# Two-layer graph attention on one core: in layer 2 the block-end steps of passes 2 to 7 stand one unit later on VectorE and ScalarE

## The edit

A third set of places, used from pass 2 on. Pass 1, and what follows the last pass, are as before.

```diff
-STEPS_AT = ((1, ...), (0, 0.5, 1, 1.5, 2.5, 4))
+STEPS_AT = ((1, ...), (0, 0.5, 1, 1.5, 2.5, 4), (1, 1.5, 2, 2.5, 3.5, 5))
...
-SUMS_AT = (2, 1)
-SIGN_LEAD = (1, 2)
+SUMS_AT = (2, 1, 2)
+SIGN_LEAD = (1, 2, 1)
...
         def scalar_unit1(act, p, g):
-            if g == SUMS_AT[1] and p > 0:
-                lead = SIGN_LEAD[1]
+            late = 1 if p == 1 else 2
+            if g == SUMS_AT[late] and p > 0:
+                lead = SIGN_LEAD[late]
                 scalar_signs1(act, p, g, 0, lead)
                 scalar_low1(act, p - 1, 0)
                 scalar_signs1(act, p, g, lead, lead + 1)
...
             def pass1(p):
-                at, earlier = STEPS_AT[1], (block_of(p - 1), head_of(p - 1))
+                at, earlier = STEPS_AT[1 if p == 1 else 2], (block_of(p - 1), head_of(p - 1))
```

More of the change, by code:

```diff
@@ L34 @@
 LOGIT = 30.0
-STEPS_AT = ((1, 1.5, 2, 2.5, 3, 4, 4.5, 5, 5.5, 6.5, 7), (0, 0.5, 1, 1.5, 2.5, 4))
+STEPS_AT = ((1, 1.5, 2, 2.5, 3, 4, 4.5, 5, 5.5, 6.5, 7), (0, 0.5, 1, 1.5, 2.5, 4), (1, 1.5, 2, 2.5, 3.5, 5))
 ALL = (1, 2, 3, 4, 5, 6, 7)
```

## The program it belongs to

```python
h = jnp.maximum(_layernorm(x, axis=-1), 0.0)
W1h, W2h, W3h = ((h @ W.T + b).reshape(n, HEADS, C) for W, b in ...)
s1 = jnp.einsum('nhc,hc->nh', W1h, a1)
s2 = jnp.einsum('nhc,hc->nh', W2h, a2)
e = jax.nn.leaky_relu(s1[:, None, :] + s2[None, :, :], ALPHA)
e = jnp.where(adj[:, :, None] == 1, e, NEG)
att = jax.nn.softmax(e, axis=1)
h_prime = jnp.einsum('ijh,jhc->ihc', att, W3h)
x = x + h_prime.reshape(n, HEADS * C)
```

## The kernel as it stood

| what | value |
|---|---|
| time, median of 3 runs | 569.52 us (568.75 to 571.42) |
| profiled execution: its own time, its span | 569.02 us, 567.2 us |
| busy, share of the span: TensorE, VectorE, ScalarE | 92%, 87%, 76% |
| TensorE busy from 465.30 to 496.60 us (one pass) | 30.45 of 31.30 us |
| VectorE and ScalarE busy in the same stretch | 26.96 and 27.24 us |
| mean of L407 and of L411 (the two masks of a unit) | 1218 to 1219 ns, 1218 to 1220 ns |
| mean of L396 (VectorE's sign tile) and of L300 (ScalarE's) | 742 ns, 1134 ns |
| duration of L506 and of L518 | 604 to 605 ns, 693 to 701 ns |
| passes 1 to 7 on TensorE | 336 to 560 us |

### One profiled run, no edit

One profiled execution on the slowest core, in us unless ns is written; L12 is line 12 of the kernel. 1 busy time (PEld: TensorE's weight loads), 2 busy tenths in 40 slices (PEclk: granted clock), 3 DMA queues, 4 the chain that ended last, 5 costly groups with the idle time before them and its releaser, 6 DMA issues.

```text
span 567.2 us, 16146 instructions
## 1 busy us (share of the span) xinstructions
PE 522.1 (92%) x6482; PEld 480.1 (85%) x6482; DVE 496.1 (87%) x922; ACT 431.8 (76%) x605; POOL 22.2 (4%) x20
## 2 busy tenths in 40 slices
PE   5769999999999999999865999999899999999994
PEld 4548888888888888888765998989899999999994
DVE  3799999899999999998589989999898969798893
ACT  0779995868686777773349999799898979798860
POOL 1300001010101010101000000000000000000000
PEclk9989999999999999999976999999999999999999
DMA  8898499999999999995217453534442280918310
GB/s 272 295 372 271 150 362 385 355 374 364 368 350 388 366 378 360 360 343 187 95 39 235 140 187 115 189 109 155 144 150 77 51 305 3 333 41 264 111 39 21
DMA packets 73424, 129.10 MB, mean 228 GB/s; under 512 B 6616, under 2 KB 14488, under 8 KB 73368
## 3 DMA queue, kind: packets, MB, share of 16 engines
q1 hardware_dynamic: 68632, 125.95, 63.8%
q10 hardware_dynamic: 4736, 2.36, 1.5%
HBM read 109.38 MB, written 18.91 MB: 226 GB/s over the span
## 4 chain that ended last, share of the span: by engine, by line
PE 70%; DVE 13%; ACT 6%; issue 5%; DVEq 0%; ACTq 0%
PE banks L459 35%; PE banks L430 35%; ACT sign L267 3%; DVE mask L407 3%; DVE mask L411 2%; ACT vals L1097 1%; ACT xy L802 1%; DVE acc L526 1%; ACT tb L506 1%; DVE edge L349 1%; DVE vals L1371 1%; DVE raw L780 1%; DVE comb_fix L532 0%; DVE xy L788 0%; DVE sign L396 0%
## 5 line engine op out<-in xcount | busy, mean ns | idle before, releaser
L430 PE MATMUL banks<-xy,mask 128*128 128x130 f16 x4096 | 246.8, 220 | 8.2 <-DVE mask L411 8.1
L430 PEld LDWEIGHTS banks<-xy,mask 128*128 128x128 fp8e4 x4096 | 243.3, 98 | 10.1 <-DVE mask L411 8.5
L459 PE MATMUL banks<-xy,mask 128*128 128x258 f16 x2048 | 231.5, 274 | 5.4 <-DVE mask L367 4.4
L459 PEld LDWEIGHTS banks<-xy,mask 128*128 128x128 fp8e4 x2048 | 199.6, 98 | 36.5 <-issue 6.2
L300 ACT ACTIVATE sign<-edge,nfc 128x1024 int8<-128x1024 f32 x201 | 212.0, 1134 | 8.5 <-DMA edge<-f_rows 8.5
L267 ACT ACTIVATE sign<-f1bc,nfc 128x512 int8 (+1 forms) x256 | 160.6, 718 | 1.1 <-DVE flag L715 1.1
L349 DVE TENSOR_SCALAR edge<-raw 128x2048 uint8<-128x2048 int32 x64 | 77.9, 1221 | 0.3 <-issue 0.2
L488 ACT ACTIVATE tb<-banks,uvcur 128x258 f32<-128x258 f32 x32 | 15.1, 473 | 57.8 <-PE banks L459 57.8
L407 DVE SCALAR_TENSOR_TENSOR mask<-f1bc,sign 128x1024 int32<-128x1024 int32 x32 | 39.0, 1219 | 8.4 <-ACT sign L300 8.4
L359 DVE SCALAR_TENSOR_TENSOR mask<-edge,sign 128x512 int32<-128x512 int32 x64 | 43.5, 680 | 1.9 <-ACT sign L267 0.8
L367 DVE SCALAR_TENSOR_TENSOR mask<-edge,mask 128x512 int32<-128x512 int32 x64 | 43.7, 683 | 0.1
(11 more groups left out here) (143 smaller groups left out, 278.0 us busy)
## 6 DMA issues: line engine op xcount, KB each, us to landing
raw<-in_adjT SPq DMA_DIRECT2D x64, 1024.0 KB, 8.2
codes<-edge SPq DMA_DIRECT2D x64, 256.0 KB, 8.2
f1bc<-codes SPq DMA_DIRECT2D x32, 512.0 KB, 5.2
featT<-codes SPq DMA_DIRECT2D x32, 512.0 KB, 4.8
edge<-f_rows SPq DMA_DIRECT2D x8, 512.0 KB, 5.4
x<-in_x ACTq DMA_DIRECT2D x4, 512.0 KB, 11.4
featT<-in_inlayer2T SPq DMA_DIRECT2D x4, 512.0 KB, 8.3
result<-x SPq DMA_DIRECT2D x3, 512.0 KB, 3.5
```

Of the source, the lines that this page charges most:

```text
L430: mm = nc.tensor.matmul(bank[k][:, 130 * kind:130 * kind + 130], mask1(g, kind)[:, c], v[:, G * g + j, hh, kind, :, :], start=False, stop= ...
L459: mm = nc.tensor.matmul(sums(L, k, 0)[kind], mask_of(L, g, kind, 0)[:, c], v[:, t, 0, kind, :, :], start=begin, stop=end)
```

## Measured

The edit hardly moved the run time (+0.3%).

| | before | after |
|---|---|---|
| time, median | 568.56 us of 16 runs (567.99 to 571.42) | 570.82 us of 16 runs (569.44 to 573.74) |
| profiled execution: its own time, its span | 569.02, 567.2 us | 570.68, 568.8 us |
| TensorE waits for masks of VectorE from pass 1 on | 8.1 us, 10 times | 1.4 us, once |
| TensorE waits for VectorE's high part | none | 8.1 us, 5 times |
| VectorE waits for sign tiles of ScalarE | 8.4 us | 18.6 us |

The ratio of after to before is 1.003, with a 95% interval of 1.0017 to 1.0043: slower by 0.3%, which on 568.56 us is 1.7 us (1.0 to 2.4); the two medians themselves differ by 2.26 us. The three runs on record ahead of the prediction had a median of 569.52 us; over 16 runs the same kernel's is 568.56.

The account below looks back on a forecast made before the run. TensorE was taken to set the time in layer 2, with 30.5 us of matmuls in a pass of about 31.4 us. Mask waits saved against banks free later summed to +1.2 us: 570.7 us, between 568.0 and 573.6.

Parts of the forecast that it names:

- the wait ahead of unit 1: TensorE's wait for unit 1's mask behind each pass end, 8.1 us in ten waits; should go in all six passes.
- pass 2's gain and loss: In pass 2 the mask wait saved and the banks coming free later were said to cancel.
- passes 3 and 4 gain 1.6 us in all: VectorE carries a lead of 2 to 3 us into passes 3 and 4, so most waits go: 1.6 us gained.
- loop through the row load: From pass 5 on, x to row load, unit 0, high part and x again: 32.4 us against 31.4 before.
- The term for the load: The row load's part of the loop from pass 5 on, behind the addition to x: 6.4 us.
- the banks of pass 5: Banks of pass 5 free about when they did, of pass 6 1.1 us later, of pass 7 2.1 us later.
- The total: Whole kernel: +1.2 us, 570.7 us; chance 0.66 of a time within 0.5%.
- The other side: Load's 6.5 us hides under VectorE's lead, six passes lose their mask wait: 564.5 us; faster by over 0.5% had chance 0.12.

## Afterwards

### Why the prediction was right in sign and total, and where its sum was short

The main cause: the change makes two things late on VectorE, and they work against each other. The high part one unit later is a gain: it lets VectorE build the masks of unit 1 before the pass end, and the wait of TensorE for them, 8.1 us in ten waits, falls to the 1.4 us of the pass that is not changed. The addition to x one unit later is a loss: in passes 5 to 7 SyncE's one queue issues the row load only after the store of x, and the loop from x over the row load, the sign tiles, units 0 and 1 and the high part back to x lasts 31.7, 33.7 and 32.5 us where a pass has 30.4 us of matmuls. Runs separate the two, beside a kernel before that took 569.41 us: with the high part late but x back behind unit 4 (and the division behind unit 3), 564.39 us; with all steps late but the row load issued ahead of the wait for x, 564.31 us; with x alone late on the kernel before, 572.95 us. The change as it is, with both late, took 570.82 us against 568.56.

Point by point:

- That the wait ahead of unit 1 comes from the place of the high part, and goes in all six changed passes: right. It went, and on the kernel before an earlier row load alone changed nothing (ratio 0.9996). One reading was loose: of the 8.1 us in ten waits, 1.4 us is the wait of pass 1, which the change leaves, and three waits of 0.9 us together stand ahead of later units in passes 2 and 4.
- That pass 2's gain and loss cancel, and passes 3 and 4 gain 1.6 us in all: the first is right, the second is too small. Counted from the same point of pass 1, pass 3 starts 0.02 us and pass 4 1.59 us earlier than before, so pass 3 alone gains the 1.6 us; TensorE ends pass 4 3.0 us earlier than before (119.6 against 122.6 us) and then waits 2.63 us for the banks of pass 5. The total does not show this, since from there on the loop through the row load sets the time.
- That from pass 5 on a loop through the row load sets the pass, of 32.4 us: the mechanism was right, one term was too small. VectorE's and ScalarE's terms came as said: 4.47 us from the row to unit 0 (4.5), 5.95 us for units 0 and 1 (6.0), 1.30 us for the high part (1.3), 14.23 us to the end of x (14.2). The term for the load, from the end of x to the row's use, was put at 6.4 us from the traces of before (6.1, 6.5 and 6.3 us); it was 5.8, 7.7 and 6.6 us, and passes 5 and 6, at whose ends the last two of them count, lasted 33.67 and 32.50 us. In the kernel with x back behind unit 4 the same term was 5.7, 6.5 and 7.4 us, so it varies from load to load.
- That the banks of pass 5 come free about when they did, those of pass 6 1.1 us later and those of pass 7 2.1 us later, with +1.2 us at the end: the trace has 0.4 us earlier, then 1.9 and 3.0 us later, and +2.0 us at the end. The step that failed is the load's term just named, which had been taken as a constant: measured against 6.4 us the three loads are off by -0.6, +1.3 and +0.2 us. They stand one behind the other in the loop, so this sums to +0.9, about the 0.8 us by which the end is later than forecast.
- The total: +1.2 us was forecast, the ratio gives +1.7 us (1.0 to 2.4). That 570.7 us lies so near the measured 570.82 is in part luck: the forecast stood on a before of 569.52 us, and the median of 16 runs is 568.56.
- The other side, "if the load's time hides, some 564.5 us", was priced right: the changed kernel with the load issued ahead of its wait took 564.31 us. What kept it from happening was visible before the change, in the 2.65 us that VectorE idled for the sign tiles of pass 6.

The Trainium skill says in "DMA: Bandwidth & Descriptors", section "Anatomy of one DMA — SWDGE (gpsimd) path", that any semaphore wait of a DMA happens on the issuing sequencer before dispatch. That section is on DMAs that GpSimd issues; this case's traces agree for SyncE's queue. In the changed kernel the row load was issued at 479.73 us, 0.5 us behind the store that waited for x; with only its place in the queue moved ahead of that wait it was issued at 458.96 us, 21.1 us ahead of the same store, so its own conditions did not hold it.

The Trainium skill's "Perfetto Trace Analysis", section "Optimization Strategy", reads a gap that repeats on the engine that should be saturated as a possible sign of too little SBUF or PSUM. Here the gap stood at five of six pass starts and the PSUM banks were what TensorE waited for, but it went away in passes 5 to 7 with no buffer added, by moving one load ahead in its queue.

### What to carry to other kernels

Before a step is moved later "because it is off the critical path", follow who waits for it, the DMA queue included: an in-order queue ties a load for the next stage to a store of the last one, and so the place of a 0.7 us step can set the length of a whole pass. Add up such a loop and compare it with the length of the stage of the bounding engine; here 29.4 us (6.4 for the load, 4.5 to unit 0, 3.0 for it, 1.3 for the high part, 14.2 to the end of x) was harmless beside passes of 31.4 us, and one unit of 3.0 us more was not. Take a load's time as a range over its instances, not as one number, once it stands in the loop that sets the time.

### What the hardware showed that was not expected

- TensorE's granted clock fell behind one of the new waits. In the changed kernel pass 5 starts at 464.54 us after 2.63 us idle, and from 465.73 to 468.66 us the rows show eight matmuls in 1.07 us instead of 0.63. The stretches from 464.5 to 470 us, from the view by stretches (stretch, length, busy us of TensorE, its weight loads, VectorE, ScalarE and GpSimd, then the granted clock, the DMA share and GB/s):

```profile
464.50:466.00 1.50, 1.47 (x22) 1.50 (x23) 1.50 (x2) 1.50 (x3) 0.00 (x0) 0.84 0.07 16
466.00:467.00 1.00, 1.00 (x12) 1.00 (x10) 1.00 (x3) 1.00 (x2) 0.00 (x0) 0.50 0.00 0
467.00:468.00 1.00, 1.00 (x12) 1.00 (x10) 1.00 (x2) 1.00 (x2) 0.00 (x0) 0.50 0.00 0
468.00:469.00 1.00, 1.00 (x12) 1.00 (x11) 1.00 (x2) 1.00 (x2) 0.00 (x0) 0.54 0.00 0
469.00:470.00 1.00, 1.00 (x20) 1.00 (x19) 1.00 (x2) 1.00 (x2) 0.00 (x0) 1.00 0.00 0
```

  0.50 is 1.2 GHz, 1.00 is 2.4 GHz. Unit 0 up to the row of its last bank took 5.29 us (464.54 to 469.83) instead of the 3.73 us of pass 6 (498.21 to 501.94), 1.6 us more. It cost nothing here, since pass 6 was held by the row and not by TensorE, which still idled 1.60 us ahead of it. In the kernel with x alone late the clock fell in the same way behind an idle 2.01 us; behind idle times of 1.99, 1.71 and 1.60 us in the changed kernel it did not. What decides this, these runs do not show. In the last pass nothing would hide such a fall. The profiled execution had the highest mean granted clock of the 16 of the changed kernel (0.975, the others 0.966 to 0.974; in 20 executions of the kernel before it was 0.970 to 0.980), so by this mean the clock was low for longer in the others. No trace shows where, and how much of the 1.7 us comes from it stays open.
- The row load of 512 KB took between 5.2 and 7.2 us from issue to use in one execution of the changed kernel (448.03 to 453.28, 479.73 to 486.95, 513.41 to 519.45), always behind a store of x and ahead of four edge loads. What makes it differ was not tried.
